# Two quarters of a batch's preparation, four steps apart or six

### What does this kernel compute?

```python
x = layernorm(x + attn(x))            # layer 1: q, k, v with LoRA, rope, causal softmax, @ wo
h = x + msa(layernorm(x) * w1 + b1)   # layer 2: full softmax over 1024 keys, @ w_proj
h = h + moe(layernorm(h) * w2 + b2)   # 8 experts, the token's best one by its gate
out = layernorm(x + h)
```

### Which lines change?

The second quarter of each batch does every one of its operations two steps later than before; the first keeps its steps. The store of the parts is issued at step 70 and 118 in place of 68 and 116. The steps of the loads, which are worked out from the store's, come out as they were (74 and 122 for the first group of each batch). Nothing that is computed changes.

```diff
 def quarter_steps(offset):
-    return {PREPARE[b] + 4 * g + offset: (b, g) for b in range(B) for g in range(NCH)}
+    return {PREPARE[b] + 6 * g + offset: (b, g) for b in range(B) for g in range(NCH)}


 TURN_ATTN, PRODUCT, OUTER = (quarter_steps(n) for n in (0, 2, 4))
 TURN_HAT, PROJECT_Q, PROJECT_K, PROJECT_V = (quarter_steps(n) for n in (7, 9, 10, 12))
 PART2_Q, PART2_K = (quarter_steps(n) for n in (10, 11))
-STORE = {PREPARE[b] + 17: b for b in range(B)}
+STORE = {PREPARE[b] + 19: b for b in range(B)}
```

### Where does the old version spend its time?

One profiled execution on the slowest core, in us unless ns is written; L12 is line 12 of the kernel. 1 busy time (PEld: TensorE's weight loads), 2 busy tenths in 40 slices (PEclk: granted clock), 3 DMA queues, 4 the chain that ended last, 5 costly groups with the idle time before them and its releaser, 6 DMA issues. The chain is left out here.

```text
span 803.1 us, 15631 instructions
## 1 busy us (share of the span) xinstructions
PE 680.2 (85%) x5354; PEld 257.7 (32%) x5355; DVE 629.0 (78%) x1541; ACT 491.6 (61%) x660; POOL 249.6 (31%) x533
## 2 busy tenths in 40 slices
PE   5636988988779888888999999999999999761994
PEld 3311233233233323222332222222222221451984
DVE  7878888888866879988799999999999980272664
ACT  1501766676548656666887777777777789411441
POOL 5631234224574422227410000000000000274586
PEclk9955999999979999999999999999999999955998
DMA  5342311334314134431043302011000000352230
GB/s 132 113 114 71 89 34 40 112 90 133 113 54 130 58 112 113 112 110 59 1 132 110 103 22 51 12 29 33 2 1 2 2 2 2 89 168 87 70 86 23
DMA packets 49657, 56.55 MB, mean 70 GB/s; under 512 B 9063, under 2 KB 39576, under 8 KB 49584
## 3 DMA queue, kind: packets, MB, share of 16 engines
q1 hardware_dynamic: 46672, 50.77, 21.9%
q0 software_dynamic: 2304, 3.75, 1.5%
q10 hardware_dynamic: 608, 1.07, 0.5%
HBM read 28.74 MB, written 26.88 MB: 69 GB/s over the span
## 5 line engine op out<-in xcount | busy, mean ns | idle before, releaser
L994 ACT ACTIVATE probs<-st 128x1024 f32<-128x1024 f32 x448 | 393.1, 930 | 128.9 <-PE st L852 126.4
L1108 DVE TENSOR_REDUCE maxima<-mx 128x1 f32<-128x512 f32 x624 | 394.2, 683 | 26.3 <-PE mx L835 23.3
L869 PE MATMUL po<-probs,vt 128*9 128x512 f32 (+3 forms) x1792 | 216.1, 555 | 4.9 <-POOL probs L726 4.6
L835 PE MATMUL mx<-km,qm 64*128 64x512 bf16 (+3 forms) x840 | 158.0, 367 | 42.3 <-DVE maxima L1108 29.1
L852 PE MATMUL st<-qm,km 64*128 64x512 bf16 (+3 forms) x896 | 160.9, 359 | 1.5 <-DVE maxima L1104 0.9
L852 PE MATMUL st<-qe,ke 64*128 64x512 bf16 (+3 forms) x896 | 160.6, 358 | 0.0
L835 PEld LDWEIGHTS mx<-km,qm 64*128 64x128 bf16 x840 | 47.9, 93 | 244.5 <-issue 132.5
L1104 DVE CUSTOM_DVE_ANT_0 masked_scores<-mask,mx 128x256 bf16<-128x256 f32 (+3 forms) x216 | 96.3, 488 | 25.6 <-PE mx L835 24.6
L707 POOL TENSOR_TENSOR msplit<-negmax,zeros 128x16 bf16<-128x16 f32 x32 | 7.0, 219 | 275.2 <-DVE negmax L1113 275.2
L726 POOL TENSOR_SCALAR_AFFINE_SELECT probs<-probs 128x256 f32<-128x256 f32 x128 | 50.4, 406 | 94.7 <-ACT probs L994 94.3
L852 PEld LDWEIGHTS st<-qm,km 64*128 64x128 bf16 x896 | 45.7, 95 | 40.6 <-ACT probs L994 18.5
(11 more groups left out here) (195 smaller groups left out, 629.8 us busy)
## 6 DMA issues: line engine op xcount, KB each, us to landing
slots<-no_token SPq DMA_DIRECT2D x16, 1028.0 KB, 6.9
qm<-parts_q SPq DMA_DIRECT2D x60, 96.0 KB
km<-parts_k SPq DMA_DIRECT2D x60, 96.0 KB
w<-in_L_ffn_w SPq DMA_DIRECT2D x8, 512.0 KB, 7.8
qe<-mparts SPq DMA_DIRECT2D x192, 2.0 KB
moe_taken<-slots SPq DMA_DIRECT2D x23, 128.5 KB
qm<-parts_q SPq DMA_DIRECT2D x30, 64.0 KB
km<-parts_k SPq DMA_DIRECT2D x30, 64.0 KB
```

The costliest lines, as they stand in the source:

```text
L835: nc.tensor.matmul(bank(key)[:, 0:w], qm[rows, n % SLOTS, qb // QPC, pair, qb % QPC * P:qb % QPC * P + P], km[rows, n % SLOTS, pair, ck * ...
L869: mm = nc.tensor.matmul(po[VW * j:VW * j + VD, q0:CH], vt[:, b, kb, H // 2 * half + PAIRS * g + pair, :], probs[:, (2 * s + pair) % PROBS, ...
L994: nc.scalar.activation(probs[:, (2 * s + pair) % PROBS, :, 0:w], st[pair][:, :, 0:w], ACT.Exp).then_inc(exp_done, 1)
L1108: nc.vector.tensor_reduce(to, scores, X, ALU.max).then_inc(taken(key)[0], 1)
```

### What were the times without the change?

| | |
|---|---|
| time, median of 3 (lowest, highest) | 806.65 us (805.7, 808.2) |
| the profiled execution: its time, its span | 805.38 us, 803.1 us |
| TensorE busy | 680.2 us (85%) |
| VectorE busy | 629.0 us (78%) |
| ScalarE busy | 491.6 us (61%) |
| GpSimd busy | 249.6 us (31%) |

### What did the forecast say?

It took VectorE's maxima to mostly pace the first stretch (steps 51 to 70) and TensorE the second (99 to 118), so only waits could move: -4 + 2.5 + 0 = -1.5 us, giving 805.0 us, range 801.0 to 809.0.

### Faster or slower?

Slower: a run takes 1.7% more time than it did.

The kernel with the change takes 821.12 us (median of 4, 819.76 to 822.62) against 806.44 us before: ratio 1.0174, interval 1.0153 to 1.0196. It is 14.7 us slower. The profiled execution spans 819.4 us.

The account below looks back on a forecast made before the run.

Parts of the forecast that it names:

- The collision at step 57: First batch, quarters collide, VectorE idles 4.46 us for the product: about 3 us of it back, 1 us from the clock.
- the late mask: Mask of step 56, started late behind the first quarter's inner normalisation (3.12 us) on GpSimd; TensorE waits 2.00 us for it.
- A new wait at step 61: First batch, second inner normalisation moved from step 59 holds the mask of step 62: 2 to 3 us come back.
- a pile of 5.4 us: GpSimd's queue at step 61 holding the mask of step 62: 3.12 + 1.17 + 1.15 us, roughly half covered by TensorE.
- In the second batch nothing moves: Steps 99 to 118: no masks, TensorE saturated at 380 to 400 us whatever the order, so 0 us expected.
- The store costs nothing: Store two steps later, but the loads behind it keep steps 74 and 122, so no cost expected.
- The way to the other side: Masks of 62 and 63 held, TensorE idles 5 us more, clock falls, only 2 us regained: 810 us; slower had 0.23.

### Why was the prediction wrong?

The forecast was 805.0 us, about 1.5 us faster (806.65 less 1.5 is 805.15), in a range of 801 to 809; the measured time is 821.1 us, 14.7 us slower.

The main cause: GpSimd makes the first quarter's third part of q and rest of k (the differences from which the last bf16 parts come) ten steps behind the start of that quarter, and the second quarter's inner normalisation four behind its own start. With the quarters six apart the two fall into one step (61 and 109); with four apart they were two steps apart. GpSimd takes the normalisation first, 4.6 us of it (239.39 to 244.00), and ScalarE and TensorE stand behind. ScalarE waited 4.78 us at step 61 and 3.58 us at step 109 for the rest of k, TensorE 5.01 us for the mask of step 62. Taking the normalisation's four scalings out of GpSimd's queue brought the changed kernel from 821.1 to 814.2 us, while the same edit in the kernel before brought 0.2%. With the rests and thirds ahead of the normalisation on GpSimd, nothing else changed, the loss of 3.5 us in steps 104 to 112 went away whole. In the first batch, where masks follow, a new order only handed the wait from one mask to the next: TensorE's waits for masks in steps 52 to 72 rose from 4.6 to 9.6 us with the change, were 9.2 us with rests, thirds and the mask of step 62 all put ahead, and were 4.6 us again with the scalings moved to VectorE, which halved the loss of these steps (6.5 to 3.2 us).

By the steps of the forecast:

- *The collision at step 57 goes, 4 us back.* The size came out: steps 52 to 60 became 3.64 us shorter, VectorE's wait for the second quarter's product went from 4.46 to 0.87 us, and the granted clock at 220 to 240 us from 0.67 and 0.83 to 0.83 and 1.00. But the late mask stayed (TensorE waits 2.03 us for it, 2.00 before), the wait of 1.66 us for the mask of step 58 became one of 1.80 us for that of step 60, and the clock fell to 0.75 at 240 to 250 us, where it had been 1.00.
- *A new wait at step 61, 2 to 3 us.* The place and the queue were right, the size was not: steps 60 to 72 cost 10.2 us. I held that TensorE's own work would cover half of a pile of 5.4 us. From the start of the normalisation to the end of the mask of step 62 it was 7.6 us (239.39 to 246.97), as the reciprocal square root ahead of the scalings (0.23 and 1.05 us) and the mask itself were left out, and TensorE waited for 5.01 of them. It waited 1.80 us more for the mask of step 60, held by the outer normalisation. The second path was missed altogether: the rest of k is awaited by ScalarE, whose queue holds the next exponentials. With the rests and thirds ahead of the normalisation this wait fell to 1.1 us, but the mask was held by 5.92 us and steps 60 to 72 cost 10.9 us.
- *In the second batch nothing moves, as there are no masks and TensorE is saturated.* Wrong by 4.6 us (steps 104 to 120). TensorE's busy 9.92 of 10 us held for the old order. With ScalarE held for 3.58 us by the rest, the scores found no free place: TensorE waited 2.00 us for the exponentials, and was busy for 8.93 and 8.52 of 10 us at 390 to 410 us. With the rests ahead of the normalisation, 0.75 us of the 4.6 stayed.
- *The store costs nothing, since the steps of the loads stay.* Wrong: the stretch of these loads, steps 72 to 88, grew by 3.5 us. The step numbers hid an order: at step 70 the send of the maxima is issued ahead of the store. The store began 28.1 us later than before, although GpSimd began the last third part of the second quarter only 11.8 us later (269.38 against 257.58). The loads came late, and TensorE waited 3.72 us for them in place of 1.84. With the store put back alone the wait was 1.99 us, this stretch was 0.34 us from its old length, and the kernel took 819.9 us. The other 1.5 us go with the granted clock (0.89, and 0.96 with the store back); it was 0.96 in a run with the store late too, so that they are the store's is not shown.
- *The way to the other side, 810 us:* masks held at step 61, TensorE idle for 5 us more and a lower clock. This happened at the mask of step 62 (5.01 us, a clock of 0.75 at 240 to 250 us), but the sum had no ScalarE behind the rests, no second batch and no store.

The Trainium skill ("PSUM — Partial Sum Buffer", section "Engine vs sequencer instructions") states that the queues of ScalarE, VectorE and GpSimd are strict first in, first out. The trace agrees: ScalarE's exponentials of step 63 start at 246.79 us, behind ScalarE's second bf16 part of k, which waited 4.78 us, and not ahead of it.

What stays open: with rests, thirds, the mask of step 62 and the store all put ahead the kernel still took 814.1 us. Of the 7.1 us left in its trace, 5.9 lie in steps 52 to 72, where TensorE's waits for masks are 4.7 us longer than before. With the scalings moved from GpSimd to VectorE these waits were as before and 3.2 us stayed. TensorE waited 2.60 us for VectorE behind the scalings; how much of the 3.2 us that makes, and how much the new places cost by themselves, was not taken apart, nor were the 1.1 us in steps 112 to 120, which no edit of the changed kernel took away. Placing the normalisation where no mask follows wasn't tried.

### What carries over to other kernels?

In a schedule of fixed step offsets, a new spacing is a new set of coincidences: list for every step and engine what falls into it, offset by offset, before asking how far apart things are on average. For each pile ask which engines stand behind its last piece in their own in-order queues; an engine that is busy for 31% of the span, like GpSimd here, can hold the others. And with two things in one step of one queue, the order in the code decides: a store that is "two steps later" may fall behind something that waits much longer.

### What did the runs show of the hardware that was not expected?

Four scalings of 128 x 128 took VectorE very different times. They are those of the second quarter's inner normalisation, moved from GpSimd to VectorE in the kernel before, then in the changed kernel (first and second fence):

```profile
233.26 1.20 DVE L1160 TENSOR_SCALAR x<-x,mean_var_inner,rstd_inner 128x128 f32<-128x128 f32 x4
```

```profile
240.66 1.16 POOL L761 TENSOR_TENSOR parts<-a_rest,parts 128x512 bf16<-128x512 f32 x1
240.72 3.01 DVE L1160 TENSOR_SCALAR x<-x,mean_var_inner,rstd_inner 128x128 f32<-128x128 f32 x4
...
241.77 1.15 POOL L753 TENSOR_TENSOR a_rest<-a_qk,parts 128x512 f32<-128x512 f32 x1
```

In the second case GpSimd ran its third and rest at the same time; single scalings took 332 to 1190 ns, the longest about as long as one of GpSimd's operations. TensorE then waited 2.60 us for VectorE's maxima, one reason why this edit left a loss of 4.25 us in steps 60 to 64. The Trainium skill ("SBUF — State Buffer", section "Who interferes with whom") states that a VectorE operation in a two-port mode and a GpSimd operation exclude each other for a whole instruction. The 1190 ns beside GpSimd's 1160 ns agree with that, and so does the second batch, where the four scalings took 2.03 us beside GpSimd's rest and 1.10 us with GpSimd idle; no run here isolates it.
